# Where a routed-expert stage keeps its small products: PSUM in place of SBUF, and one bank for both halves of the expert input

## The edit

Two tiles of SBUF go, and VectorE's products are written in place into the PSUM bank that they read. The copies and subtractions behind them read the bank. ScalarE makes `low.hi` first and takes the two copies into `low_pair` from it, so that the bank is read by one engine at a time. Both halves of the expert input use the bank `xe`: `inputs` gets an argument k and is called at two places of TensorE's order, ahead of `low_rank` (k = 0) and between the halves of `down` (k = 1), each time behind the sum that empties the bank; `xe_sum` is split in the same way on VectorE, its first half ahead of `dlow_low`, its second behind `low_product`.

```diff
-        low32 = m.sb("low32", CT)
-        dlow32 = m.sb("dlow32", CT, parts=KR)
-        feat = [xe_bank, dlow_bank]
...
-            def inputs(g, u, slot):
+            def inputs(g, u, k, slot):
                 c = u % CHUNKS
-                for k in range(DK):
-                    pe.matmul(feat[k][:, :], ...
+                if not (isinstance(g, int) and g == u == k == 0):
+                    pe.wait_ge(xe32_ready, 2 * count(g, u) + k)
+                pe.matmul(xe_bank[:, :], ...
...
                         _, _, cols = PAIRS[n]
+                        pe.wait_ge(pair_hi, 2 * count(g, u) + n + 1)
                         pe.wait_ge(pair_ready, 2 * count(g, u) + n + 1)
...
                     gate_up(g, u, u // CHUNKS, not before)
                     if before:
-                        pe.wait_ge(xe32_ready, 2 * count(g, u + (1 if last and u == UNITS - 1 else 2)))
-                        down_low(g, u - 1, (u - 1) // CHUNKS % 2)
+                        down_low(g, u - 1, slot)
+                    if ahead:
+                        if u in (2, CHUNKS + 2):
+                            pe.wait_ge(w_ready, g * 2 + (1 if u == 2 else 2))
+                        inputs(g, u + 2, 0, (u + 2) // CHUNKS % 2)
                     if not (last and u == UNITS - 1):
                         pe.wait_ge(xe_lo, count(g, u + 2))
                         low_rank(g, u + 1, (u + 1) // CHUNKS % 2)
-                    if not (last and u >= UNITS - 2):
-                        if u in (2, CHUNKS + 2):
-                            pe.wait_ge(w_ready, g * 2 + (1 if u == 2 else 2))
-                        if before:
-                            pe.wait_ge(dlow32_ready, count(g, u))
-                        inputs(g, u + 2, (u + 2) // CHUNKS % 2)
                     if before:
-                        down(g, u - 1, (u - 1) // CHUNKS % 2, first and u == 1)
+                        down(g, u - 1, 0, slot, first and u == 1)
+                    if ahead:
+                        inputs(g, u + 2, 1, (u + 2) // CHUNKS % 2)
+                    if before:
+                        down(g, u - 1, 1, slot, first and u == 1)
...
             def low_high(g, u):
                 act.wait_ge(low32_ready, count(g, u + 1))
+                act.activation(low.hi[:, :], low_bank[:, :], ACT.Copy).then_inc(low_hi, 1)
+                act.wait_ge(low_hi, count(g, u + 1))
                 for hi, _, cols in PAIRS:
-                    act.activation(low_pair[hi, cols], low32[hi, :], ACT.Copy).then_inc(pair_hi, 1)
-                act.activation(low.hi[:, :], low32[:, :], ACT.Copy).then_inc(low_hi, 1)
+                    act.activation(low_pair[hi, cols], low.hi[hi, :].bitcast(F32), ACT.Copy).then_inc(pair_hi, 1)
...
-                dve.tensor_tensor(low32[:, :], low_bank[:, :], spread[c][:, :], ALU.mult).then_inc(low32_ready, 1)
+                dve.tensor_tensor(low_bank[:, :], low_bank[:, :], spread[c][:, :], ALU.mult).then_inc(low32_ready, 1)
...
-                    dve.tensor_tensor(low_pair[lo, cols], low32[hi, :], low_pair[hi, cols].bitcast(F32), ALU.subtract
+                    dve.tensor_tensor(low_pair[lo, cols], low_bank[hi, :], low.hi[hi, :].bitcast(F32), ALU.subtract
...
-                dve.tensor_tensor(dlow32[:, :], dlow_bank[0:KR, :], spread[c][0:KR, :], ALU.mult).then_inc(dlow32_ready, 1)
+                dve.tensor_tensor(dlow_bank[0:KR, :], dlow_bank[0:KR, :], spread[c][0:KR, :], ALU.mult).then_inc(dlow32_ready, 1)
...
                         dlow_product(g, u - 1)
+                    if ahead:
+                        dve.wait_ge(xe_lo, count(g, u + 2))
+                        xe_sum(g, u + 2, 0)
+                    if not (first and u == 0):
                         dlow_low(g, u - 1)
                     if not (last and u == UNITS - 1):
                         low_product(g, u + 1)
-                    if not (last and u >= UNITS - 2):
-                        dve.wait_ge(xe_lo, count(g, u + 2))
-                        xe_sum(g, u + 2)
+                    if ahead:
+                        xe_sum(g, u + 2, 1)
                     if not (last and u == UNITS - 1):
                         low_low(g, u + 1)
```

More of the change, by code:

```diff
@@ L1542, in down_low, with down @@
                           ).then_inc(dlow_ready, 1)
-            def down(g, u, slot, first):
-                for k, at, rows in ((0, D1_AT, P), (1, D2_AT, B2)):
-                    if k:
[L1548 to L1559, removed]
+            def down(g, u, k, slot, first):
+                at, rows = ((D1_AT, P), (D2_AT, B2))[k]
+                if k:
+                    pe.wait_ge(dlow_lo, count(g, u + 1))
+                for i in range(2):
+                    if not first and k == 0:
+                        pe.wait_ge(r_ready, 4 * count(g, u) - 2 + 2 * i)
+                    for j in range(2):
+                        t = 2 * i + j
+                        mm = product(pe, y_bank[i][:, j * D:(j + 1) * D],
+                                     innerT[u % 2][0:rows, k * CT + t * P:k * CT + (t + 1) * P],
+                                     W[slot][0:rows, at:at + D], first=k == 0 and j == 0, last=k == 1,
+                                     skip_group_check=True)
+                    if k:
+                        mm.then_inc(y_ready, 1)
             def turn(g, first, last):
@@ L1564, in turn @@
                     gate_up(g, u, u // CHUNKS, not before)
+                    slot, ahead = (u - 1) // CHUNKS % 2, not (last and u >= UNITS - 2)
                     if before:
-                        pe.wait_ge(xe32_ready, 2 * count(g, u + (1 if last and u == UNITS - 1 else 2)))
-                        down_low(g, u - 1, (u - 1) // CHUNKS % 2)
+                        down_low(g, u - 1, slot)
[3 more added lines that the diff above has]
+                        inputs(g, u + 2, 0, (u + 2) // CHUNKS % 2)
                     if not (last and u == UNITS - 1):
@@ L1571, in turn @@
                         low_rank(g, u + 1, (u + 1) // CHUNKS % 2)
-                    if not (last and u >= UNITS - 2):
-                        if u in (2, CHUNKS + 2):
-                            pe.wait_ge(w_ready, g * 2 + (1 if u == 2 else 2))
-                        if before:
-                            pe.wait_ge(dlow32_ready, count(g, u))
-                        inputs(g, u + 2, (u + 2) // CHUNKS % 2)
-                    if before:
-                        down(g, u - 1, (u - 1) // CHUNKS % 2, first and u == 1)
-            inputs(0, 0, 0)
-            pe.wait_ge(xe32_ready, 2)
-            inputs(0, 1, 0)
+                    if before:
+                        down(g, u - 1, 0, slot, first and u == 1)
[3 more added lines that the diff above has]
+                        down(g, u - 1, 1, slot, first and u == 1)
+            for u in range(2):
+                for k in range(DK):
+                    inputs(0, u, k, 0)
             pe.wait_ge(xe_lo, 1)
@@ L1591, in _ @@
             down_low(LAST, UNITS - 1, 1)
-            down(LAST, UNITS - 1, 1, False)
+            for k in range(DK):
+                down(LAST, UNITS - 1, k, 1, False)
         @block.scalar
@@ L1665, in _, with xe_sum @@
         def _(dve):
-            def xe_sum(g, u):
+            def xe_sum(g, u, k):
                 c = u % CHUNKS
[L1668 to L1671, removed]
+                dve.wait_ge(xe_ready, 2 * count(g, u) + k + 1)
+                dve.tensor_tensor(xe32[:, k * CT:(k + 1) * CT], xe_bank[:, :],
+                                  xT32[:, k * B * S + c * CT:k * B * S + (c + 1) * CT], ALU.add).then_inc(xe32_ready, 1)
             def low_product(g, u):
@@ L1746, in normalise @@
                                       ).then_inc(even_ready, 1)
-            xe_sum(0, 0)
+            for k in range(DK):
+                xe_sum(0, 0, k)
             dve.wait_ge(xe_hi, 1)
@@ L1751, in _ @@
             dve.wait_ge(xe_lo, 1)
-            xe_sum(0, 1)
+            for k in range(DK):
+                xe_sum(0, 1, k)
             low_product(0, 0)
@@ L1771, in turn @@
                     inner_product(g, u, 1, first and u == 0)
+                    ahead = not (last and u >= UNITS - 2)
                     if not (first and u == 0):
                         dlow_product(g, u - 1)
+                    if ahead:
+                        dve.wait_ge(xe_lo, count(g, u + 2))
+                        xe_sum(g, u + 2, 0)
+                    if not (first and u == 0):
                         dlow_low(g, u - 1)
```

17 lines of the change are left out of this document (8 added, 9 removed).

## The computation

```python
def _fused_linear(x, W, qa, qb, scale, w):
    out = x @ W.T
    a = jnp.einsum('th,krh->tkr', x, qa)
    b = jnp.einsum('tkr,khr->tkh', a, qb)
    mix = jnp.einsum('tkh,tk->th', b, w)
    return out + scale[None, :] * mix
...
def expert(muW, gW, gqa, gqb, gs, uW, uqa, uqb, us, dW, dqa, dqb, ds, w):
    xe = x + w @ muW.T
    gate = jax.nn.silu(_fused_linear(xe, gW, gqa, gqb, gs, w))
    up = _fused_linear(xe, uW, uqa, uqb, us, w)
    return _fused_linear(gate * up, dW, dqa, dqb, ds, w)
```

## Baseline

| | before |
|---|---|
| median of 3 runs | 999.36 us (998.17 to 1001.8) |
| profiled execution | 1000.12 us, of which the span is 998.5 us |
| TensorE products busy | 906.4 us, 91% |
| VectorE busy | 667.7 us, 67% |
| ScalarE busy | 518.9 us, 52% |
| GpSimd busy | 376.8 us, 38% |
| expert stage | from 582.7 us to the end of the span |

### One profiled run, no edit

The page is one execution under the profiler, slowest core; times in us unless marked ns, Lnnn a source line. Parts: engine busy times, 40 slices in busy tenths (PEclk is TensorE's granted clock), DMA queues, the critical chain, the costliest instruction groups (busy, mean ns, idle before and its releaser), DMA issues. The chain is left out here.

```text
span 998.5 us, 15713 instructions
## 1 busy us (share of the span) xinstructions
PE 906.4 (91%) x5588; PEld 791.6 (79%) x5588; DVE 667.7 (67%) x1315; ACT 518.9 (52%) x1218; POOL 376.8 (38%) x252
## 2 busy tenths in 40 slices
PE   6899999999999997878698978999999999999993
PEld 5799999999999995757577856878787878787882
DVE  4756465565556564657569758777777777778775
ACT  4555574655665553234343436556565556565543
POOL 1721231212221211326215227464656565656420
PEclk9899999999999998889788989999999999999996
DMA  6300000000000001200010112020202020200002
GB/s 222 97 1 22 1 21 11 11 11 11 11 11 11 0 12 49 81 1 1 1 61 8 69 48 74 31 81 24 82 22 83 22 81 21 81 21 22 22 1 85
DMA packets 16428, 37.97 MB, mean 38 GB/s; under 512 B 2048, under 2 KB 6912, under 8 KB 15232
## 3 DMA queue, kind: packets, MB, share of 16 engines
q1 hardware_dynamic: 15744, 35.29, 10.5%
q0 software_dynamic: 640, 2.10, 0.7%
HBM read 34.76 MB, written 2.62 MB: 37 GB/s over the span
## 5 line engine op out<-in xcount | busy, mean ns | idle before, releaser
L234 POOL TENSOR_TENSOR att_probs<-att_probs,att_share 128x512 f32<-128x512 f32 x64 | 66.4, 1039 | 192.1 <-DVE att_share L517 192.1
L1459 POOL TENSOR_TENSOR all_xT_hi<-moe_xe,all_xT_hi 128x1024 fp32r<-128x1024 f32 x31 | 80.7, 2603 | 99.5 <-ACT all_xT_hi L1598 98.6
L421 ACT ACTIVATE att_probs<-att_score,att_bias 128x128 f32<-128x128 f32 x256 | 90.7, 380 | 42.1 <-DVE att_bias L508 41.9
L1467 POOL TENSOR_TENSOR all_xT_lo<-moe_inner,all_xT_lo 128x512 fp32r<-128x512 f32 x64 | 84.3, 1317 | 72.4 <-ACT all_xT_lo L1637 69.0
L1637 ACT ACTIVATE all_xT_lo<-moe_inner 128x512 fp32r<-128x512 f32 x64 | 40.3, 630 | 92.5 <-DVE moe_inner L1707 92.5
L1707 DVE TENSOR_TENSOR moe_inner<-moe_gu,moe_silu 128x512 f32<-128x512 f32 x64 | 43.9, 686 | 62.3 <-ACT moe_silu L1633 58.8
L554 DVE SCALAR_TENSOR_TENSOR att_OT_lo<-att_mix,att_bv,att_OT_hi 128x512 fp32r<-128x512 f32 x64 | 45.9, 750 | 58.8 <-ACT att_OT_hi L459 58.8
L459 ACT ACTIVATE att_OT_hi<-att_mix,att_bv 128x512 fp32r<-128x512 f32 x64 | 43.6, 704 | 66.6 <-PE att_mix L50 66.5
L48 PE MATMUL att_proj<-att_xT_hi,att_Wq_hi 128*128 128x256 f32 x256 | 74.8, 292 | 1.3 <-DVE att_Wq_lo L482 0.5
L48 PE MATMUL att_acc<-att_Wo_hi,att_OT_hi 128*128 128x256 f32 x256 | 73.0, 285 | 1.6 <-DVE att_OT_lo L554 1.6
L295 PEld LDWEIGHTS att_score<-att_KT,att_QT 128*128 128x128 f32 x512 | 63.2, 198 | 12.0 <-issue 9.1
(11 more groups left out here) (298 smaller groups left out, 2923.1 us busy)
## 6 DMA issues: line engine op xcount, KB each, us to landing
all_stage<-in_expert_w SPq DMA_DIRECT2D x8, 1152.0 KB, 5.5
moe_spread<-soft_dram SPq DMA_DIRECT2D x64, 128.0 KB
all_scale<-in_expert_scale SPq DMA_DIRECT2D x8, 320.0 KB, 5.9
att_xT<-in_xT SPq DMA_DIRECT2D x8, 256.0 KB, 3.1
att_stage<-in_Wq SPq DMA_DIRECT2D x4, 512.0 KB, 7.3
att_stage<-in_Wo SPq DMA_DIRECT2D x4, 512.0 KB, 6.2
att_x_tok<-in_x_tok POOLq DMA_DIRECT2D x8, 256.0 KB, 3.1
out<-all_r SPq DMA_DIRECT2D x4, 512.0 KB, 4.4
```

Of the source, the lines that this page charges most:

```text
L234: pool.tensor_tensor(p3, p3, each, ALU.mult).then_inc(prob_ready, 1)
L421: ins = act.activation(p_[:, c], score[b][:, c], ACT.Exp, bias=bias[b][:, h:h + 1], scale=SCALE, accum_out=m_[:, h:h + 1])
L1459: pool.tensor_tensor(xe[u % 2].lo[:, :], xe32[:, :], xe[u % 2].hi[:, :].bitcast(F32), ALU.subtract).then_inc(xe_lo, 1)
L1467: pool.tensor_tensor(innerT[u % 2].lo[at], inner[at], innerT[u % 2].hi[at].bitcast(F32), ALU.subtract).then_inc(inner_lo, 1)
```

## Timing with the edit

New time over old: 0.983, so faster.

The changed kernel takes 982.19 us (median of four runs, 980.49 to 983.64), the kernel before 998.76 on the same chip (four runs, 997.74 to 1001.8): a ratio of 0.983, with a 95% interval of 0.9806 to 0.9855. Five further rounds gave 980.87 against 999.11, 0.9822 (0.9803 to 0.9841). Two runs of the kernel before that stood beside the first experiments, 1491.53 and 1788.98 us, were in a slow state and are left out throughout.

What follows compares the result with a forecast made beforehand. TensorE, busy 91% of the span, was taken as the bound, so only its idle time could be won. Pairs -14.9, first pair -2.0, start +1.7, end -1.0 gave -16.2: 983.2 us for a median, whole range 979.5 to 990.5.

Steps and rivals of the forecast that it cites:

- The subtractions: VectorE's three low_low and one dlow_low subtractions, one operand in PSUM: 0.69 us each, whatever GpSimd does.
- The rule weighed in the prediction: Skill's VectorE access cost, some 125 ns on PSUM against 60 on SBUF: 0.065 us more per subtraction; rows disagreed.
- The products in place: VectorE's L1677 and L1690 writing into the PSUM bank they read: 0.68 us taken, bounds 0.67 and 1.35.
- Margins: Undisturbed unit: 0.8 us to spare before the second half of down; first units of pairs lose about 0.1 us.
- the pairs: Six pairs of units in which the next expert's weights are split: 15.5 us lost there, -14.9 forecast.
- The start: Expert stage's first units, inputs waiting in the shared bank: +1.7 us, bounds +0.9 and +2.6.
- The end: Unit 30 and the last one, with shorter L1695 waits: -1.0 us, bounds -0.5 and -1.5.
- Half: Rival: ScalarE's copy and GpSimd's weight split lead in the pairs, which keep half their loss; 990.7 us, chance 0.14.
- the stretch stays: Rival: GpSimd holds PSUM operands too, pairs keep 15.5 us, only order helps: about -5, 994 us; chance 0.07.
- Slower: Rival: in-place PSUM product takes far longer, 1005 us at 2.2 us an instruction; chance 0.05.
- The upper bound of the in-place product: In-place product at 1.35 us: 0.67 in six first units, twice at the end, once at the start; +6, 989.
- more: Rival: start costs only 0.9, end gives 1.5, first units keep nothing, unit 1 gives one: -19.2, 980.2; chance 0.10.

Runs made afterwards that it cites:

- the added sums: The changed kernel with VectorE's sum k = 0 done once or twice more in every unit, into a spare tile: 989.93 and 1011.58 us.
- the order alone: The changed kernel with both products written to SBUF tiles again, everything else kept: 999.03 us, ratio 0.9999 to the kernel before.
- the start's two: The changed kernel with own banks for the first three units' inputs, 980.74 us; the same with expert 1's weights split ahead of the first unit, 978.23 us.
- one sum more: The changed kernel with VectorE's sum k = 0 done once more in every unit, into a spare tile: 989.93 us, ratio 0.9912 to the kernel before.
- the low-rank product alone: The kernel before with only the low-rank product left in its PSUM bank and ScalarE's new order in low_high: 984.64 us, ratio 0.9866.
- the halves: The kernel before with GpSimd's split of the input made by two instructions of 512 columns, a wait between them: 994.67 us, ratio 0.996.
- banks of their own: The changed kernel with the inputs of the first three units in idle banks of y and down: 980.74 us, ratio 0.9825 to the kernel before.
- the early split: The changed kernel with own banks for the first inputs and expert 1's weights split ahead of the first unit: 978.23 us, again 977.93.
- the last comparison: Five rounds on one chip: the changed kernel 980.87 us; with own banks at the start and expert 1's weights split early, 977.93 us.

## Review

### Why the prediction was right, step by step

**The subtractions.** 0.69 taken, medians of 0.682 to 0.692 measured, and no hold. The rule weighed in the prediction, of a dearer PSUM access (the Trainium skill, Perfetto Trace Analysis, Optimizing Scalar/DVE Operations), is not borne out: 0.682 for the low part of down from PSUM, against a minimum of 0.682 from SBUF alone.

**The products in place.** 0.68 taken out of 0.67 to 1.35. They take 0.692 and 0.680, 0.01 more than with an SBUF output: reading and writing one bank costs nothing to speak of.

**Margins.** In the undisturbed unit: 0.8 us forecast for the low part of down, 0.76 shown by the added sums. In first units about 0.1 us was to be lost each time, and nothing is: VectorE's down low-rank product (L1689) starts 7.43 us into the unit (700.57), where the forecast had placed it at some 8.05 from the wait that it ended in the unit of before. That leaves 0.69 us of slack (702.60 to 703.29).

**Not priced.** An undisturbed unit now takes 11.59 us instead of 11.55, with no idle time of TensorE in either. The kernels whose inputs stand at two places all show 11.59 (the changed one, the order alone, the start's two and, undisturbed, one sum more), those with the inputs at one place 11.55 (the low-rank product alone, the halves). Over 24 units that is 1.0 us, which hides the other error: the pairs lost all of their 15.5, not 14.9. The waits for the pair copies are not the cause, since the low-rank product alone has them too, and PSUM is not, since the order alone shows it. In an undisturbed unit the distances from start to start grow a little in many places: 9 ns in gate_up, 11 in down, 21 in the 13 products between, of which 17 at low_rank and 3 at the inputs themselves. Whether the products' alternation makes this, or the inputs' own waits, stays open.

**The start.** +1.7 forecast, +1.77 measured, and undone by banks of their own (-2.1). The parts fit less well than the sum: unit 0 begins 2.14 us later and takes 0.43 more, and unit 1 takes 12.84 instead of the 13.63 that the forecast left as it was. ScalarE's chain does not lead alone in unit 1, as the forecast had it: the early split of the weights takes 0.85 of its 2.0 us excess (13.61 to 12.76).

**The end** is the term that was mis-sized: -1.0 forecast, with -1.5 as its bound, -3.0 measured. Unit 30 gives 1.05, its down waiting 0.17 us instead of 1.23; the last unit and what follows give 1.94. The forecast took 0.46 for the shorter L1695 in each of two waits, and next to nothing for the queue ahead of it. In unit 30 the subtraction gives what was forecast, and the queue ahead of it as much again: VectorE's second inner product starts 7.19 us into the unit, before 7.76. This is the order's work, since with the order alone unit 30 takes 12.04 us, half way from 12.58 to 11.53. About half of the 1.94 is TensorE's clock. These are windows in the last unit with their granted clock (third number from the end), of the kernel before, of the changed one (two stretches), and of the one with banks of its own at the start:

```profile
976.20:979.60 3.40, 3.09 (x13) 2.95 (x14) 1.25 (x4) 0.37 (x1) 0.00 (x0) 0.51 0.02 5
```

```profile
957.00:963.00 6.00, 4.29 (x29) 3.66 (x29) 3.48 (x7) 2.23 (x4) 1.19 (x1) 1.00 0.00 0
963.00:967.30 4.30, 1.69 (x12) 1.49 (x12) 3.92 (x16) 2.42 (x5) 0.00 (x0) 1.00 0.00 0
```

```profile
958.40:961.80 3.40, 3.40 (x13) 2.51 (x12) 1.85 (x4) 0.30 (x1) 0.00 (x0) 0.50 0.00 0
```

Where the clock stands at 0.5 for 3.4 us, at the lower of its two levels (1.2 GHz), the same code from the last gate_up to the end takes 31.75 us; where it stays at 2.4 GHz there, 30.72 to 30.74 (the changed kernel, the early split, and both with added sums). So 1.0 us of the 3.0 is a clock that did not fall in the middle of the last unit, in the profiled execution at least and if the fall costs before what it costs after; the forecast had not looked at the clock there. It goes with the execution: the early split, run again in the last comparison, had the fall (0.56 granted from 956 to 958 us) and 31.71 us. So this us is no gain to count on; the change's own part of the end is about -2.0. (The four profiles whose last units still subtract the low part of down from SBUF all have the fall, the seven of the changed ending two. The change may make it rarer; these are too few to say.)

**The medians.** The profiled executions differ by 19.6 us and the medians by 16.6: that of before (1000.12) lies 1.4 above its median of 998.76, that of after (980.49) 1.7 below its own. The 2.05 ahead of the stage and the us of the clock are of that size together. So part of the closeness of 983.2 is luck: inside the stage the profiles give 17.6 us, 16.6 without the clock's, where the forecast had 16.2, and the end's error and the pairs' are set off in part by the 1.1 us that the longer undisturbed unit costs.

**The rivals.** "Half" and "the stretch stays" are excluded by 11.59 in every unit from 2 to 29. The 5 us that "the stretch stays" left to the order were too many: the order alone gave none. "Slower" works as a mechanism, but decides earlier than worked out: it was to eat the whole gain from 0.8 + 0.54 = 1.34 us more per unit, and 1.44 already lies 12.7 us over before. On a line between the two kernels with added sums (8.9 us under the same runs of before at 0.72, 12.7 over at 1.44) it crosses near 1.0, an estimate. The upper bound of the in-place product (0.67 more, +6, 989) was near the 989.93 that 0.72 more gave, but not by its parts: in the profiles the stage is 7.6 us longer, 4.5 in the six pairs, 2.9 at the start and 0.2 at the end, where the bound had 4, 0.7 and 1.3. The ends of the range don't follow from the working as it stands: "more" comes to 980.2, not 979.5, and "half" without any price for a slow write already to 990.7, not 990.5. With 982.19 nothing hangs on that.

### What to carry to other kernels

A VectorE line whose median is its minimum but whose maximum is two to four times that is not a slow instruction: look for what the neighbour engine runs at that time, and whether the long ones end at a fixed distance after it. Here moving one operand to PSUM removed the hold, and an order that only moved the held instructions about brought nothing in the whole, since the same delay came back under another wait's name. A buffer that is shared to save space is paid for where no work covers its waits, at the start of the stage; price the first units by themselves.

### What had not been expected of the hardware

- A product of VectorE that writes into the PSUM bank it reads takes 0.692 us (64x512) and 0.680 (128x512), against 0.683 and 0.673 with an SBUF output.
- A held subtraction ends 0.54 to 0.55 us after the GpSimd instruction beside which it began, whether that instruction takes 1.3, 2.6 or 5.2 us; alone it takes 0.68 to 0.69.
- GpSimd gains from the other engine's change: its split of the input takes 2.40 us instead of 2.65, and its busy time fell by 10 us.
- With the inputs' two 512-column products apart from each other a unit of 62 products takes 0.04 us longer, without idle time.
- The clock's fall at the start of the stage is longer after the change: it stands at 0.50 for some 10 us (581.6 to 591.9) instead of 6.8 (583.7 to 590.5), with TensorE's waits between the inputs. With banks of their own for the inputs it is 6.8 again.
